# Expert layer of a vision block: paired 64-row products, a bias inside Gelu, and the order of gather and scatter

**Trace summary.** The page is one execution under the profiler, slowest core; times in us unless marked ns, Lnnn a source line. Parts: engine busy times, 40 slices in busy tenths (PEclk is TensorE's granted clock), DMA queues, the critical chain, the costliest instruction groups (busy, mean ns, idle before and its releaser), DMA issues.

```text
span 1105.1 us, 18154 instructions
## 1 busy us (share of the span) xinstructions
PE 853.3 (77%) x5610; PEld 723.2 (65%) x5611; DVE 317.9 (29%) x981; ACT 333.3 (30%) x710; POOL 363.4 (33%) x311
## 2 busy tenths in 40 slices
PE   1561777846789738973468999889999999999994
PEld 1450455624567525643358898789998898898994
DVE  4111434346245517783670000000100000000100
ACT  2255424465334455422001221212222121222220
POOL 7034202322003221100011454435455444444553
PEclk9985698868897658995557998989999999999998
DMA  7302400023000040010712323873524565544223
GB/s 154 92 1 54 103 20 1 1 53 93 1 1 1 25 109 1 1 47 1 199 32 65 84 39 80 229 199 63 128 39 105 143 148 144 124 113 93 46 40 102
DMA packets 61104, 82.18 MB, mean 74 GB/s; under 512 B 8625, under 2 KB 46594, under 8 KB 61026
## 3 DMA queue, kind: packets, MB, share of 16 engines
q1 hardware_dynamic: 43202, 61.51, 20.7%
q0 software_dynamic: 17856, 20.07, 11.1%
HBM read 60.55 MB, written 14.86 MB: 68 GB/s over the span
## 4 chain that ended last, share of the span: by engine, by line
DMA 19%; PE 19%; issue 11%; DVEq 1%; DVE 1%; POOLq 0%; POOL 0%; ACT 0%; ACTq 0%
DMA acc_dram<-ys,ixs 15%; PE ps L1233 9%; PE ps L1226 5%; DMA xg<-rows_dram,ixg 4%; PE ps L1227 4%; PE ps L1219 1%; PE ps L1220 0%; DVE ixs L1356 0%; POOL acc_dram L1147 0%; DVEq L1349 0%; DVE ys L1354 0%; POOLq L1140 0%; DVEq L1357 0%; POOL xg L1133 0%; DVEq L1354 0%
## 5 line engine op out<-in xcount | busy, mean ns | idle before, releaser
L1147 POOL DMA_INDIRECT acc_dram<-ys,ixs x92 | 146.1, 1588 | 252.2 <-DVE ixg L1357 152.7
L1226 PE MATMUL ps<-xa,w1a 128*128 128x128 f32 x1104 | 220.9, 282 | 7.1 <-issue 6.0
L1227 PE MATMUL ps<-xb,w1b 65*128 65x128 f32 x1104 | 216.9, 278 | 0.0
L1233 PE MATMUL ps<-w,ht 128*128 128x192 f32 x1104 | 205.3, 337 | 12.6 <-issue 6.5
L1233 PEld LDWEIGHTS ps<-w,ht 128*128 128x128 f32 x1104 | 183.5, 195 | 22.3 <-issue 21.8
L1189 ACT ACTIVATE ht<-ps 128x768 f32<-128x768 f32 x92 | 74.6, 811 | 394.3 <-PE ps L1227 394.3
L1226 PEld LDWEIGHTS ps<-xa,w1a 128*128 128x128 f32 x1104 | 172.7, 194 | 15.5 <-issue 13.6
L1354 DVE TENSOR_SCALAR ys<-ps,xg 128x192 f32<-128x192 f32 x92 | 38.4, 418 | 468.7 <-PE ps L1233 261.8
L1227 PEld LDWEIGHTS ps<-xb,w1b 65*128 65x128 f32 x1104 | 170.8, 195 | 0.0
L533 ACT ACTIVATE a_t<-ps,cols 128x384 f32<-128x384 f32 x144 | 83.6, 581 | 188.9 <-PE ps L691 187.1
L691 PE MATMUL ps<-l_row,sel 96*128 96x384 f32 x144 | 74.5, 518 | 77.2 <-DMA l_row<-lo 43.0
(11 more groups left out here) (221 smaller groups left out, 778.0 us busy)
## 6 DMA issues: line engine op xcount, KB each, us to landing
w<-in_L_ffn_W SPq DMA_DIRECT2D x32, 576.0 KB
w1a<-in_L_ffn_W SPq DMA_DIRECT2D x32, 384.0 KB
x_in<-in_x SPq DMA_DIRECT2D x36, 192.0 KB, 3.4
w1b<-in_L_ffn_W SPq DMA_DIRECT2D x32, 192.0 KB
u_row<-ub SPq DMA_DIRECT2D x18, 156.0 KB, 3.4
rows_dram<-row SPq DMA_DIRECT2D x6, 336.0 KB, 3.7
h<-in_L_tok_pos_emb SPq DMA_DIRECT2D x6, 288.0 KB
l_row<-xt SPq DMA_DIRECT2D x12, 144.0 KB, 3.3
```

Of the source, the lines that this page charges most:

```text
L1147: pool.indirect_dma_start(acc_dram, bass.IndirectOffsetOnAxis(ixs[:, j:j + 1], 0), ys[:, j, :], None, compute_op=ALU.add).then_inc(s["adde ...
L1226: pe.matmul(dst, w1a[:, k, c * 128:(c + 1) * 128], xa[:, x, :], start=True, stop=False)
L1227: last = pe.matmul(dst, w1b[:, k, c * 128:(c + 1) * 128], xb[:, x, :], start=False, stop=True)
L1233: last = pe.matmul(ps[:, b, 0:D], ht[:, x, c * BLK:(c + 1) * BLK], w2[:, k, c, :], start=(c == 0), stop=(c == MC - 1))
```

**Old kernel.**

- time, median of 3 runs: 1105.95 us (1103.83 to 1107.51)
- profiled execution, its own time: 1106.89 us
- span of the profiled execution: 1105.1 us
- busy: TensorE matmul, weight load: 853.3 us (77%), 723.2 us (65%)
- busy: VectorE, ScalarE, GpSimd: 317.9 us (29%), 333.3 us (30%), 363.4 us (33%)
- read from and written to HBM: 60.55 MB, 14.86 MB

**Task.**

```python
def _L0_ffn_ref(x, Wg, bg, Wge, bge, W1, b1, W2, b2):
    G, E = (4, 8)
    KG, KE = (2, 2)
    D, M = (192, 768)
    ...
    xf = x.reshape(-1, D)
    comb = _combine_weights(xf, Wg, bg, Wge, bge)   # (2304, 32), four entries of a row are not zero
    h = jax.nn.gelu(jnp.einsum('nd,edm->nem', xf, W1) + b1, approximate=False)
    y = jnp.einsum('nem,emd->ned', h, W2) + b2
    out = jnp.einsum('ne,ned->nd', comb, y)
    return out.reshape(shp)

h = _L0_tok_ref(x, L0_tok_W, L0_tok_b, L0_tok_pos_emb)
h = h + _L0_attn_ref(_layernorm(h, axis=-1), ...)
h = h + _L0_ffn_ref(_layernorm(h, axis=-1), ...)
```

**Change tried.** The last 64 rows of W1 lie in two halves of the partitions: its left 384 columns on partitions 0 to 63, its right 384 on 64 to 127. The last 64 columns of a row are stored twice in rows_dram (288 floats a row instead of 224, in three stores a half round instead of one), so that the second transpose gives them on both halves of the partitions. Two 64-row products, each on one half and into its own bank of PSUM, follow two 128-row products. b1 leaves the products: it is transposed once into columns and is the bias of Gelu, which becomes six activations a block, each with its own bias column. ScalarE's two copies of the transposed rows become one. GpSimd issues the gather for a place ahead of the scatter from it, and the first four rounds of its loop are written out.

```diff
@@ -33,7 +33,9 @@
...
 NR = GROUPS + NE
-ROWW = D + NE
+ROWN = D + NE
+REST = D - 128
+ROWW = D + REST + NE
 TOPK = 4
...
@@ -274,7 +276,10 @@
...
                 for th in range(2):
-                    sp.dma_start(by_strip(rows_dram, q, th), row[64 * th:64 * th + 64]).then_inc(s["stored"], 16)
+                    mine, to = row[64 * th:64 * th + 64], by_strip(rows_dram, q, th)
+                    sp.dma_start(to[:, :, 0:D], mine[:, :, 0:D]).then_inc(s["stored"], 16)
+                    sp.dma_start(to[:, :, D:D + REST], mine[:, :, 128:D]).then_inc(s["stored"], 16)
+                    sp.dma_start(to[:, :, D + REST:ROWW], mine[:, :, D:ROWN]).then_inc(s["stored"], 16)
                 sp.wait_ge(s["res"], (q + 1) * 3)
...
@@ -290,7 +295,7 @@
...
             sp.wait_ge(s["pad_set"], 32)
-            sp.wait_ge(s["stored"], 64 * Q)
+            sp.wait_ge(s["stored"], 128 * Q)
...
@@ -543,7 +548,7 @@
...
                     if q > 0:
-                        act.wait_ge(s["stored"], 64 * q)
+                        act.wait_ge(s["stored"], 128 * q)
                     for g in range(WP):
...
@@ -1072,16 +1077,17 @@
...
         xg = lb("xg", [128, SETR, ROWW])
-        xa = lb("xa", [128, 2, BLK])
-        xb = lb("xb", [65, 2, BLK])
+        x_t = lb("x_t", [128, 2, 2, BLK])
         w1a = lb("w1a", [128, WRING, M])
-        w1b = lb("w1b", [65, WRING, M])
+        w1b = lb("w1b", [128, WRING, M // 2])
+        b1_row = lb("b1_row", [NE, M])
+        b1_col = lb("b1_col", [128, MC * NE])
         w2 = lb("w2", [128, WRING, MC, D])
...
                    "added", "x_t", "x_e", "h_pe", "h_act", "y_pe", "y_dve",
-                   "w_in0", "w_in1", "w_in2", "w_in3", "w_ready", "out_done", "b1_one"):
+                   "w_in0", "w_in1", "w_in2", "w_in3", "w_ready", "out_done", "b1_in", "b1_pe", "b1_set"):
             s[n_] = sem("p2_" + n_)
...
@@ -1097,12 +1103,13 @@
...
                 one = (lambda ap: ap[e]) if isinstance(e, int) else (lambda ap: ap[bass.ds(e, 1)][0])
-                w1, w2_, b1 = one(t["L0_ffn_W1"]), one(t["L0_ffn_W2"]), one(t["L0_ffn_b1"])
+                w1, w2_ = one(t["L0_ffn_W1"]), one(t["L0_ffn_W2"])
                 sp.dma_start(w1a[:, j, :], w1[0:128, :]).then_inc(w_in_[j], 16)
-                sp.dma_start(w1b[0:64, j, :], w1[128:D, :]).then_inc(w_in_[j], 16)
-                sp.dma_start(w1b[64:65, j, :], b1.rearrange("(a m) -> a m", a=1)).then_inc(w_in_[j], 16)
+                for h in range(2):
+                    sp.dma_start(w1b[64 * h:64 * h + 64, j, :], w1[128:D, MH * h:MH * h + MH]).then_inc(w_in_[j], 16)
                 sp.dma_start(w2[:, j, :, :], w2_.rearrange("(c p) d -> p c d", p=128)).then_inc(w_in_[j], 16)
+            sp.dma_start(b1_row[:], t["L0_ffn_b1"]).then_inc(s["b1_in"], 16)
             for e in range(WRING):
...
@@ -1137,18 +1144,23 @@
...
             groups = used(pool)
-            with pool.Fori(0, NBLK // SETR) as r, pool.If(r <= groups):
+
+            def scatter(j, b):
+
+                pool.wait_ge(s["y_dve"], b + 1)
+                pool.sem_inc(s["passed"], 1)
+                gather(j)
+                if not isinstance(b, int) or b > 0:
+                    pool.wait_ge(s["added"], b * 16)
+                pool.sem_inc(s["passed"], 1)
+                pool.indirect_dma_start(acc_dram, bass.IndirectOffsetOnAxis(ixs[:, j:j + 1], 0), ys[:, j, :], None,
+                                        compute_op=ALU.add).then_inc(s["added"], 16)
+
+            for j in range(SETR):
+                scatter(j, j)
+            with pool.Fori(1, NBLK // SETR) as r, pool.If(r <= groups):
                 for j in range(SETR):
-
-                    pool.wait_ge(s["y_dve"], r * SETR + j + 1)
-                    if j > 0:
-                        pool.wait_ge(s["added"], (r * SETR + j) * 16)
-                    pool.sem_inc(s["passed"], 1)
-                    pool.indirect_dma_start(acc_dram, bass.IndirectOffsetOnAxis(ixs[:, j:j + 1], 0), ys[:, j, :], None,
-                                            compute_op=ALU.add).then_inc(s["added"], 16)
-                    gather(j)
-                pool.wait_ge(s["added"], (r + 1) * SETR * 16)
-                pool.sem_inc(s["passed"], 1)
+                    scatter(j, r * SETR + j)
             for j in range(SETR):
...
@@ -1165,16 +1177,17 @@
...
         def _(act):
-            act.wait_ge(s["b1_one"], 1)
+            act.wait_ge(s["b1_pe"], 1)
+            act.activation(b1_col[:], ps[:, 5, 0:MC * NE], ACT.Copy).then_inc(s["b1_set"], 1)
+            act.wait_ge(s["b1_set"], 1)
             act.wait_ge(s["ready"], 1)
...
                 if not (isinstance(t_, int) and t_ < 2):
-                    act.wait_ge(s["h_pe"], t_ - 1)
-                act.activation(xa[:, j, :], ps[:, 5 * j, 0:BLK], ACT.Copy)
-                act.activation(xb[0:64, j, :], ps[0:64, 5 * j, BLK:2 * BLK], ACT.Copy).then_inc(s["x_e"], 1)
+                    act.wait_ge(s["h_pe"], 2 * (t_ - 1))
+                act.activation(x_t[:, j].rearrange("p k n -> p (k n)"), ps[:, 5 * j, 0:2 * BLK], ACT.Copy).then_inc(s["x_e"], 1)
...
@@ -1182,12 +1195,15 @@
...
-                    act.wait_ge(s["h_pe"], t_ + 1)
+                    e = act.value_load(e_tab[0:1, bass.ds(t_, 1)], min_val=0, max_val=NE - 1)
+                    act.wait_ge(s["h_pe"], 2 * (t_ + 1))
                     if not fixed or t_ >= 2:
...
                     b = 1 + 2 * (j % 2)
-                    act.activation(ht[:, j % 2, :].rearrange("p (b m) -> p b m", b=2), ps[:, b:b + 2, 0:MH], ACT.Gelu)\
-                        .then_inc(s["h_act"], 1)
+                    for c in range(MC):
+                        last_ = act.activation(ht[:, j % 2, c * BLK:(c + 1) * BLK], ps[:, b + c // 3, (c % 3) * BLK:(c % 3 + 1) * BLK], ACT.Gelu,
+                                               bias=b1_col[:, bass.ds(e + c * NE, 1)])
+                    last_.then_inc(s["h_act"], 1)
                     x_out(t_ + 1, (j + 1) % 2)
...
@@ -1205,6 +1221,11 @@
...
                         .then_inc(s["oh_used"], 1)
+            pe.wait_ge(s["b1_in"], 16)
+            for c in range(MC):
+                last = pe.transpose(ps[:, 5, c * NE:(c + 1) * NE], b1_row[:, c * 128:(c + 1) * 128], ident[0:NE, 0:NE])
+            last.then_inc(s["b1_pe"], 1)
+            pe.wait_ge(s["b1_set"], 1)
             pe.wait_ge(s["ready"], 1)
...
@@ -1217,15 +1238,19 @@
...
                 pe.transpose(ps[:, 5 * (j % 2), 0:BLK], xg[:, j, 0:128], ident[:])
-                pe.transpose(ps[0:64, 5 * (j % 2), BLK:2 * BLK], xg[:, j, 128:D], ident[:]).then_inc(s["x_t"], 1)
+                pe.transpose(ps[:, 5 * (j % 2), BLK:2 * BLK], xg[:, j, 128:256], ident[:]).then_inc(s["x_t"], 1)
...
-                for c in range(MC):
-                    dst = ps[:, b + c // 3, (c % 3) * BLK:(c % 3 + 1) * BLK]
-                    pe.matmul(dst, w1a[:, k, c * 128:(c + 1) * 128], xa[:, x, :], start=True, stop=False)
-                    last = pe.matmul(dst, w1b[:, k, c * 128:(c + 1) * 128], xb[:, x, :], start=False, stop=True)
-                last.then_inc(s["h_pe"], 1)
+                for c in range(MC // 2):
+                    cols = slice(c * BLK, (c + 1) * BLK)
+                    for h in range(2):
+                        pe.matmul(ps[:, b + h, cols], w1a[:, k, MH * h + c * 128:MH * h + (c + 1) * 128], x_t[:, x, 0], start=True, stop=False)
+                    for h in range(2):
+                        r = slice(64 * h, 64 * h + 64)
+                        last = pe.matmul(ps[:, b + h, cols], w1b[r, k, c * 128:(c + 1) * 128], x_t[r, x, 1], start=False, stop=True)
+                        if c == MC // 2 - 1:
+                            last.then_inc(s["h_pe"], 1)
...
@@ -1287,9 +1312,6 @@
...
                 dve.wait_ge(s["tab"], n[0])
-
-            dve.memset(xb[64:65, :, :], 1.0).then_inc(s["b1_one"], 1)
-
...
@@ -1349,12 +1371,15 @@
...
                     dve.wait_ge(s["y_pe"], t_)
-                    if not fixed or t_ > SETR:
+                    if not fixed and j > 0:
                         dve.wait_ge(s["added"], 16 * (t_ - SETR))
-                    dve.tensor_scalar(ys[:, b, :], ps[:, 6 + b % 2, 0:D], xg[:, b, bass.ds(e + D, 1)], None, ALU.mult)\
+                    dve.tensor_scalar(ys[:, b, :], ps[:, 6 + b % 2, 0:D], xg[:, b, bass.ds(e + D + REST, 1)], None, ALU.mult)\
                         .then_inc(s["y_out"], 1)
...
                     dve.tensor_copy(ixg[:, b:b + 1], ix[:, bass.ds(t_ - 1 + SETR, 1)]).then_inc(s["y_dve"], 1)
+                    if not fixed and j == SETR - 1:
+                        dve.wait_ge(s["added"], (t_ - j) * 16)
+                        dve.sem_inc(s["passed"], 1)
...
```

More of the change, by code:

```diff
@@ L139, in tower @@
         h2 = sb("h2", [TP, Q, WP, D])
-        row = sb("row", [TP, WP, ROWW])
+        row = sb("row", [TP, WP, ROWN])
         combt = sb("combt", [NE, WP, TP])
@@ L778, in weights @@
                 for e in range(3):
```

(4 more changed lines are left out.)

**Forecast.** With TensorE's block shortened, serial scatters were to bound the expert stage at about 4.92 us a block instead of 5.42: 0.50 x 92 = 46 us less, 1 us back for row stores, about 1061 us, range 1036 to 1088.

**After the run.** Run time went up by 5.8%.

| kernel | time, median (us) | ratio to before, 95% interval |
|---|---|---|
| before, same chip | 1104.89 | |
| changed | 1169.28 (1167.98 to 1171.71) | 1.0582 [1.0554, 1.0610] |

The account below looks back on a forecast made before the run.

Parts of the forecast that it names:

- TensorE's work on a block of 128 rows: Expert stage, 92 blocks: TensorE's time per block falls from 4.85 us to 4.2 to 4.5, close to the scatter cycle.
- Pairs would gain 0.11 to 0.22 us each: Expert stage: six short products of 0.22 us become three pairs on disjoint row halves, saving 0.33 to 0.67 us per block.
- Six Gelus have the second layer to hide behind: Expert stage: six Gelus instead of one lengthen ScalarE's turn, but hide behind the output products, about 2 us.
- The gather ahead of the scatter frees TensorE from late rows: Expert stage: the gather issued ahead removes late gathers and adds nothing to a scatter chain that waits for landings.
- Below that the serial scatters hold the pace near 4.92 us: Expert stage: blocks follow the serial scatter chain with its slow landings, about 4.92 us each instead of 5.42.
- The rival that was named, slower landings of the scatter: Wider gathered rows and denser weight loads raise mean landing to 4.8 us, chain 5.57 us, time 1120 us; slower: chance 0.08.
- Smaller row stores cost 1 to 2 us: First stage: the smaller row stores cost perhaps 1 to 2 us.

**Why the prediction was wrong.**

The forecast was 1061 us, faster by 4%; the kernel took 1169.3, slower by 5.8% [1.0554, 1.0610]. It had TensorE's work on a block of 128 rows fall from 4.85 us to between 4.2 and 4.5, so that the scatters, each after the landing of the one before, would set the pace of the blocks. "Pace" below is the mean distance between starts of scatters; it rose from 5.47 to 6.06 us.

**The main cause.** Two additions lengthen the loop that TensorE goes through for each block, from 4.85 us in a block without waits to 6.07 on average, and both come from how the work was ordered, not from how much there is. First, 128-row and 64-row products alternate, with six changes a block, and each change costs TensorE about 0.2 us: with the products of one block grouped by height, two changes in place of six, the first layer fell from 3.19 to 2.39 us and the time from 1169 to 1098.9 us. (That kernel did not compute the whole layer; the one with both remedies, below, did, and its first layer is as short.) Second, six Gelus stand ahead of the copy that the next block's first layer waits for: with the copy moved ahead of them, and nothing else, TensorE's gap of 0.78 us a block was gone and the time 1106.6 us. With both the kernel took 1061.1 us.

**Pairs would gain 0.11 to 0.22 us each: the sign was wrong.** The forecast took the gain from 64-row products of the scan in the kernel's first part, and that they overlap was read rightly: in a row, 64-row records over 128 columns advance every 0.057 us and 128-row ones every 0.111, so a pair gains 0.22. But it took some 0.3 us at the end of the scan's group for a tail, and put no price on a change between heights. The rows of the kernel before have that price, in TensorE's weight loads:

```profile
301.42 0.63 PEld L703 LDWEIGHTS ps<-u_row,b_diag 64*128 64x128 f32 x8 [0.23 <-issue]
302.27 0.64 PEld L617 LDWEIGHTS ps<-ident,x_p 128*128 128x128 f32 x6 [0.23 <-issue]
```

The loads stand idle for 0.23 us ahead of the 64-row group and for 0.23 us behind it, and from its start to the next group's 0.85 us pass, 0.20 more than eight records at 0.081 (half of the 0.163 us of a 128-row record over 192 columns). In the changed kernel the pairs gain 3 x 0.22 = 0.67 us a block and the six changes cost 6 x 0.2 = 1.2, which is the 0.5 us by which the first layer grew (2.70 to 3.19). With the pairing alone undone the kernel took 1137.7 us, so as interleaved it cost some 32 us. The Trainium skill has the rule, under "TensorEngine Tiling (Array Packing)", Key Properties: "Mode switching requires drain"; it gives no time. The traces agree and put 0.19 to 0.20 us to it.

**Six Gelus have the second layer to hide behind: wrong.** The forecast put ScalarE's longer turn at nothing, because it is shorter than the second layer (about 2 us): it compared two durations. The loop has more in it: first layer of block t, Gelu of t, copy for t + 1, and then the way from the copy's end to TensorE's first load. The rows of before show that this loop was already full:

```profile
905.44 0.81 ACT L1189 ACTIVATE ht<-ps 128x768 f32<-128x768 f32 x1 [4.38 <-PE ps L1227]
906.15 0.27 ACT L1176 ACTIVATE xa<-ps 128x128 f32<-128x128 f32 x1
906.31 0.26 ACT L1177 ACTIVATE xb<-ps 64x128 f32<-64x128 f32 x1
```

The copies end at 906.57, and the next first layer's loads start at 907.28, 0.71 us later, the very moment at which the second layer's loads end. In the changed kernel:

```profile
902.72 1.66 ACT L1204 ACTIVATE ht<-ps,b_col 128x128 f32<-128x128 f32 x6 [4.10 <-PE ps L1251]
904.23 0.42 ACT L1190 ACTIVATE x_t<-ps 128x256 f32<-128x256 f32 x1
```

The copy ends 2.17 us after the transposes began, against 1.44 before, and the first load comes 0.78 us after it: 2.95 us in all, against 2.10 for transposes and second layer. The difference is this block's gap of 0.85 us. With one Gelu in place of six, and b1 left out, the kernel took 1105.6 us. "ScalarE: Activation LUTs" of the Trainium skill, under What ACT_TABLE_LOAD costs, gives 186 ns + 0.833 ns a column for an activation, some 93 ns more for a bias operand, and 93 ns of overlap; an estimate from that is 826 ns for the one Gelu (measured 811) and 1849 ns for the six (measured 1660). For the six the measurement decides.

**The gather ahead of the scatter frees TensorE from late rows: right.** Alone in the kernel before it took the pace from 5.47 to 5.10 us and the time from 1099.9 to 1080.2 us, and TensorE's waits for rows from 10.6 to 3.0 us in 350. The changed kernel has no such waits at all, but its longer loop would hide late rows anyway; no run puts the old order back into it, so what the new order is worth there isn't shown. That a loop longer by 1.2 us cost only 0.6 us a block is because the waits for DMA, which the kernel before had between its 4.85 and 5.47 us, vanished under the longer loop.

**Below that the serial scatters hold the pace near 4.92 us: borne out, once the two costs are away.** With the copy ahead and the products grouped, TensorE's shortest block takes 4.52 us and the pace is 4.94, with the scatters as 42.9% of the chain; a scatter's landing takes 4.07 us on average and 0.80 pass to the next start, 4.87 us together. The forecast gave no working for 4.92, which lies between its 4.37 (from the median landing, 3.6 us) and its 5.2 (from one slower landing); the mean landing of the kernel before, 4.11 us, would have given 4.91. That this kernel's 1061.1 us is the very time that was forecast for the changed one is therefore no accident in the scatters' term, but it says nothing for the terms of TensorE and ScalarE.

**The rival that was named, slower landings of the scatter, did not happen.** The mean landing was 4.12 us in the changed kernel and 4.11 before, and between 700 and 1050 us the changed kernel's chain holds no scatter. The right rival was in the change itself.

**Smaller row stores cost 1 to 2 us: not seen.** Ahead of the first of these stores the changed kernel was already 3 us behind in its profiled execution, and it was still 3 us behind when the expert part began.

The costs per block nearly add up: to the 5.10 us of the kernel before with the gather ahead come 0.36 for the interleaved pairs and 0.65 for the Gelus ahead of the copy, which makes 6.11 where the pace is 6.06. The two remedies don't: grouping alone gains 0.75 us and the copy ahead alone 0.68, but both together 1.12, because the scatters then hold the pace.

**What to carry to other kernels.**

Products of less than full height can run in pairs, but a pair saves only half of its own length and each change of height costs a fixed time: count the changes, and group products by height before pairing them. Before lengthening an engine's turn that seems hidden, walk the whole loop that comes back to it, its hand-over times too, and look for what the next stage waits for: work that nothing waits for soon belongs behind it. When a kernel is held by several near-equal limits (here 4.85 us of TensorE and some 4.9 of scatters), a gain in one is capped by the next, and a loss counts only as far as it goes beyond the others. For a chain of serial transfers, reckon with the mean landing and not with the median.

**What the runs showed of the hardware.**

- A change between 128-row and 64-row products costs TensorE 0.19 to 0.20 us at the 2.4 GHz level, in either direction (four 128-row records and the change 0.64 us, four 64-row records and the change 0.42); 65-row products among 128-row ones cost no such change (groups of four records every 0.45 us).
- Within a run of 64-row products on the two halves in turn a record costs 0.057 us, half of the 0.111 us of a 128-row record.
- From the end of ScalarE's copy to TensorE's first load of the products that wait for it 0.52 to 0.92 us passed in the changed kernel, 0.69 on average over 57 blocks, of the order of a whole activation.
- Six Gelus over 128 columns with a bias of their own took 1.66 us where one over 768 took 0.81.
- The scatters of 128 rows of 192 floats landed 3.6 us after their start at the median and 4.0 to 4.1 on average in every kernel here, with single ones up to 7.1; at least 0.80 us passed from a landing to the next start.
